# The experts' second bias: from a TensorE matmul to rows on all partitions, weighed and added by VectorE

## The diff under test

The second bias comes as 128 rows: each of the two experts' rows of 256 is spread by DMA over 64 partitions, two transfers a pair in place of one, into a tile of 128 partitions. VectorE multiplies the tile by the tokens' weights one pair ahead, and the weighing becomes (PSUM x weight) + tile. The bias's matmul goes, and the first matmul of each group starts its accumulation. The refill of the bias now waits for the weighing of the pair that used the buffer before. `pair_of` and its setup on GpSimd go too.

```diff
-        b2_s = [x_flat[0:2, 2048 + n * D:2048 + (n + 1) * D] for n in range(4)]
-        b2_s += [yr[0:2, 3072 + n * D:3072 + (n + 1) * D] for n in range(2)]
+        b2_s = [x_flat[:, 2048 + n * D:2048 + (n + 1) * D] for n in range(4)]
+        b2_s += [yr[:, 3072 + n * D:3072 + (n + 1) * D] for n in range(2)]
...
+            def second_bias(u, p):
+
+                for e in range(2):
+                    sp.dma_start(b2_s[u][CAP * e:CAP * (e + 1), :],
+                                 b2[p][e:e + 1, :].to_broadcast([CAP, D])).then_inc(b_ring[u].s, 16)
...
             for u in range(RING):
                 if u not in (1, 2, 3):
                     weights(u, u, first=(u > 0))
-                sp.dma_start(b2_s[u], b2[u]).then_inc(b_ring[u].s, 16)
+                second_bias(u, u)
             weights(RING, NP - 1)
...
                     sp.wait_ge(y2m.s, y2m.now((r - 1) * RING + u, 1))
                     weights(u, r * RING + u, first=False)
-                    sp.dma_start(b2_s[u], b2[r * RING + u]).then_inc(b_ring[u].s, 16)
+                    sp.wait_ge(yws.s, (r - 1) * RING + u + 3)
+                    second_bias(u, r * RING + u)
...
+            def weigh_bias(p, u, r):
+                dve.wait_ge(b_ring[u].s, b_ring[u].now(r, 2))
+                dve.tensor_scalar(b2_s[u], b2_s[u], wcol[:, bass.ds(p, 1)], None, ALU.mult)\
+                    .then_inc(bws, 1)
+
             def weigh(p, u, free):
+                dve.wait_ge(bws, p + 1)
                 dve.wait_ge(y2m.s, y2m.now(p, 1))
                 if free is not None:
                     dve.wait_ge(*free)
-                dve.tensor_scalar(ye[u % RING], bank(5 + u % 2)[:, 0:D], wcol[:, bass.ds(p, 1)],
-                                  None, ALU.mult).then_inc(yws.s, 1)
+                dve.scalar_tensor_tensor(ye[u % RING], bank(5 + u % 2)[:, 0:D],
+                                         wcol[:, bass.ds(p, 1)], b2_s[u], ALU.mult, ALU.add)\
+                    .then_inc(yws.s, 1)
...
                     second_half(p + 1)
                     weigh(p, u, (scattered[u % 2], 16 * (3 * r + u // 2 - 2)))
                     hidden_bias(p + 1)
+                    weigh_bias(p + 1, (u + 1) % RING, r + (u + 1) // RING)
...
-                pe.wait_ge(b_ring[u].s, b_ring[u].now(r, 1))
...
-                pe.matmul(y[:, 0:D], pair_of, b2_s[u], start=True, stop=False,
-                          skip_group_check=True)
                 for sl in range(S):
...
-                                           w2_of[v][:, e, sl, m, :], start=False,
+                                           w2_of[v][:, e, sl, m, :], start=(m == 0),
```

More of the change, by code:

```diff
@@ L276, in build @@
         b1_s = yr[:, 2048:2432].rearrange("p (e c a) -> p e c a", e=NP, a=2)
-        pair_of = yr[0:2, 2432:2560]
         HB = x_flat[:, 0:1024]
         hb = x_flat[:, 1024:2048]
-        b2_s = [x_flat[0:2, 2048 + n * D:2048 + (n + 1) * D] for n in range(4)]
-        b2_s += [yr[0:2, 3072 + n * D:3072 + (n + 1) * D] for n in range(2)]
+        b2_s = [x_flat[:, 2048 + n * D:2048 + (n + 1) * D] for n in range(4)]
+        b2_s += [yr[:, 3072 + n * D:3072 + (n + 1) * D] for n in range(2)]
         flat = [m[:, :, :].rearrange("p k n -> p (k n)") for m in (wkv_s, wq_s, wo_s)] + [row]
@@ L387, in build @@
         w2_ring = [signal(f"w2_ring{n}", 1, 16) for n in range(RING + 1)]
-        b_ring = [signal(f"b_ring{n}", 1, 16) for n in range(RING)]
+        b_ring = [signal(f"b_ring{n}", 2, 16) for n in range(RING)]
         gix = signal("gix", 1)
@@ L419, in build @@
         offs = sem("offs")
+        bws = sem("bws")
         SHIFTED, CHOSEN, TOPK = 36, 47, 53
@@ L591, in _ @@
             for g in w1_ring + w2_ring + b_ring:
-                sp.sem_inc(g.s, 16)
+                sp.sem_inc(g.s, g.per * g.unit)
+            def second_bias(u, p):
+                for e in range(2):
+                    sp.dma_start(b2_s[u][CAP * e:CAP * (e + 1), :],
+                                 b2[p][e:e + 1, :].to_broadcast([CAP, D])).then_inc(b_ring[u].s, 16)
             sp.wait_ge(lge.s, lge.now(B - 1, 1))
@@ L614, in _ @@
             refill(NP // RING - 1, range(RING - 1))
-            sp.wait_ge(y2m.s, y2m.now(NP - RING - 1, 1))
-            sp.dma_start(b2_s[RING - 1], b2[NP - 1]).then_inc(b_ring[RING - 1].s, 16)
+            sp.wait_ge(yws.s, NP - RING + 2)
+            second_bias(RING - 1, NP - 1)
             sp.wait_ge(scattered[1], 16 * APART // 2)
@@ L763, in _ @@
             pool.memset(off[64:P, :], float(B * T)).then_inc(offs, 1)
[L764 to L767, removed]
             pool.wait_ge(topk, TOPK)
@@ L1173, in _ @@
             then(dve.tensor_copy(icol, icf))
-            dve.wait_ge(offs, 4)
+            dve.wait_ge(offs, 2)
             then(dve.tensor_scalar(jcf, icf, off, None, ALU.add))
@@ L1213, in _ @@
             hidden_bias(0)
+            weigh_bias(0, 0, 0)
             for u in range(RING):
@@ L1216, in _ @@
                 hidden_bias(u + 1)
+                weigh_bias(u + 1, (u + 1) % RING, (u + 1) // RING)
                 weigh(u, u, None)
@@ L1231, in _ @@
                     hidden_bias(p + 1)
+                    weigh_bias(p + 1, u + 1, NP // RING - 1)
                 if u >= RING - B:
@@ L1867, in join_part @@
                                  skip_group_check=True)
-            pe.wait_ge(offs, 4)
             tokens(0, 0, 0)
```

## The program it belongs to

```python
cap = int(CAP_FACTOR * T / E)                    # 1.5 * 2048 / 48 = 64
vals, idx = jax.lax.top_k(logits.T, cap)
w = jax.nn.softmax(vals, axis=-1)
xg = xf[idx]
h = jax.nn.gelu(jnp.einsum('ecd,esdm->ecsm', xg, W1) + b1[:, None], approximate=False)
y = jnp.einsum('ecsm,esmk->ecsk', h, W2) + b2[:, None]
y = y.reshape(E, cap, D) * w[..., None]
out = jnp.zeros_like(xf).at[idx.reshape(-1)].add(y.reshape(-1, D))
```

## Where the time went without the edit

| | |
|---|---|
| median of 3 runs | 717.75 us (717.19 to 718.52) |
| the profiled execution's own time | 715.91 us |
| its span in the profile | 713.8 us |
| TensorE matmul busy | 595.8 us (83%) |
| VectorE busy | 361.1 us (51%) |
| GpSimd busy | 193.0 us (27%) |
| moved by DMA | 120.69 MB, mean 169 GB/s |

### Its profile

The page is one execution under the profiler, slowest core; times in us unless marked ns, Lnnn a source line. Parts: engine busy times, 40 slices in busy tenths (PEclk is TensorE's granted clock), DMA queues, the critical chain, the costliest instruction groups (busy, mean ns, idle before and its releaser), DMA issues.

```text
span 713.8 us, 11692 instructions
## 1 busy us (share of the span) xinstructions
PE 595.8 (83%) x3966; PEld 346.4 (49%) x3966; DVE 361.1 (51%) x791; ACT 276.8 (39%) x456; POOL 193.0 (27%) x251
## 2 busy tenths in 40 slices
PE   3799999999979888999999988720099999999945
PEld 2557667574845445565555554310045545545522
DVE  4673534143166765675687565159623334334435
ACT  3142241404127655667666566110033333333203
POOL 2251403131121131122123223010134444443224
PEclk9899999999969999999999999865589999999976
DMA  7794000010522322152233461048069999998755
GB/s 238 253 377 154 2 0 0 0 60 1 169 77 79 133 87 91 63 187 78 75 105 132 148 191 74 0 170 371 7 212 382 396 398 394 404 397 289 185 165 217
DMA packets 41159, 120.69 MB, mean 169 GB/s; under 512 B 3697, under 2 KB 25889, under 8 KB 38049
## 3 DMA queue, kind: packets, MB, share of 16 engines
q1 hardware_dynamic: 35536, 113.17, 43.1%
q0 software_dynamic: 4608, 6.29, 4.3%
q10 hardware_dynamic: 976, 0.73, 0.4%
HBM read 96.07 MB, written 22.02 MB: 165 GB/s over the span
## 4 chain that ended last, share of the span: by engine, by line
PE 70%; DVE 13%; issue 5%; ACT 5%; DMA 5%; POOL 1%; SPq 0%; ACTq 0%; DVEq 0%; POOLq 0%
PE PS L1824 12%; PE PS L1534 7%; PE PS L1543 6%; PE PS L1687 5%; PE PS L1618 4%; PE PS L1700 4%; PE PS L1856 4%; PE PS L1659 4%; PE PS L1837 3%; DVE Mx L1022 3%; PE PS L1505 2%; PE PS L1610 2%; PE PS L1522 2%; PE PS L1850 2%; PE PS L1655 2%
## 5 line engine op out<-in xcount | busy, mean ns | idle before, releaser
L1022 DVE TENSOR_REDUCE Mx<-PS 128x1 f32<-128x384 f32 (+3 forms) x176 | 102.9, 635 | 53.0 <-PE PS L1659 52.6
L1371 ACT ACTIVATE arena<-PS 128x512 f32<-128x512 f32 (+1 forms) x176 | 90.7, 560 | 46.5 <-PE PS L1687 45.0
L742 POOL TENSOR_SCALAR_AFFINE_SELECT arena<-arena 128x512 f32<-128x512 f32 x64 | 40.8, 637 | 178.9 <-ACT arena L1371 178.9
L1687 PE MATMUL PS<-arena 99*128 99x512 bf16 (+3 forms) x256 | 62.9, 308 | 11.6 <-ACT arena L1371 9.5
L1659 PE MATMUL PS<-arena 96*128 96x128 bf16 (+3 forms) x256 | 63.5, 307 | 0.0
L1534 PE MATMUL PS<-arena 128*128 128x512 f32 x128 | 56.1, 593 | 3.2 <-ACT arena L1286 1.6
L1543 PE MATMUL PS<-arena 128*128 128x256 f32 x256 | 55.9, 379 | 0.0
L1443 ACT ACTIVATE X<-X 128x512 f32<-128x512 f32 x48 | 29.4, 630 | 62.0 <-DVE X L1192 62.0
L1543 PEld LDWEIGHTS PS<-arena 128*128 128x128 f32 x256 | 48.6, 190 | 6.6
L1185 DVE COPY X<-PS 128x512 f32<-128x512 f32 x24 | 16.6, 692 | 68.9 <-PE PS L1824 68.9
L1700 PE MATMUL PS<-arena 128*32 128x128 f32 (+3 forms) x512 | 48.5, 449 | 1.1 <-POOL arena L742 1.0
(11 more groups left out here) (205 smaller groups left out, 1013.4 us busy)
## 6 DMA issues: line engine op xcount, KB each, us to landing
ring_a<-experts SPq DMA_DIRECT2D x12, 2048.0 KB, 15.8
arena<-experts SPq DMA_DIRECT2D x12, 2048.0 KB, 17.6
ring_a<-experts SPq DMA_DIRECT2D x12, 512.0 KB, 12.2
sums<-zrow SPq DMA_DIRECT2D x3, 2048.0 KB, 20.4
arena<-pieces SPq DMA_DIRECT2D x32, 192.0 KB
arena<-experts SPq DMA_DIRECT2D x12, 512.0 KB, 14.3
arena<-pieces SPq DMA_DIRECT2D x32, 128.0 KB
pieces<-arena SPq DMA_DIRECT2D x4, 768.0 KB, 3.7
```

What stands on the lines that cost most here:

```text
L742: pool.affine_select(out=pb[j % 2][:, :, 0:P], in_=pb[j % 2][:, :, 0:P], compare_op=ALU.is_ge, fill=0.0, base=0, pattern=[[0, GH], [1, P]] ...
L1022: dve.tensor_reduce(Mx[:, g % 2, i, heads[0]:heads[-1] + 1], bank(score_banks[(g * NSH + u) % 3])[:, 0:len(heads) * w] .rearrange("p (h n) ...
L1371: act.activation(pb[j % 2][:, heads[0]:heads[-1] + 1, 0:w], bank(exp_banks[(g * NSH + n) % 2])[:, 0:len(heads) * w] .rearrange("p (h n) -> ...
L1687: mm = pe.matmul(bank(exp_banks[(g * NSH + n) % 2])[:, a * w:(a + 1) * w], KTs[0:SX, g * GH + h, j * P:(j + 1) * P], QTs[0:SX, g * GH + h, ...
```

## Expected

TensorE was taken to pace the expert stage, with DMA engines already full. Removing 24 x 0.62 = 14.9 us, less 4 to 12 lost waiting for weights, was said to leave about 8 us: 710 us, range 702 to 717.

## Measured

The edit cost 0.67% of the run time.

The kernel after takes 721.22 us (median of 20 runs) against 717.47 us before (median of 20): ratio 1.0067, 95% interval 1.0045 to 1.0089. It is slower, by less than 1%. The ratio is that of the fast runs, which leaves out one of the 20 (729.31 us). The profiled execution has a span of 717.6 us against 713.8.

What follows compares the result with a forecast made beforehand.

Steps and rivals of the forecast that it cites:

- The change takes 0.62 us from TensorE in each pair, 14.9 us in all if nothing else takes over: Expert stage: dropping the second bias's matmul shortens TensorE's 6.68 us a pair by 0.62 us, over 24 pairs.
- VectorE can carry it: Expert stage: VectorE, busy 7.39 of 20 us, has room for the pre-weighing, which comes ahead of nothing urgent.
- TensorE meets a wait for weights late in the stage: Late expert stage: a faster TensorE asks for weights that full DMA engines can't bring faster; 4 to 12 us lost.
- The last weights land near 650 us; the copies cost 0.33 to 0.85 us a pair and push them to 656 to 664 us, so 4 to 12 of the 14.9 us are lost: Last of 17 refilled pairs: bias transfers delay weights by 6 to 14 us, while unhindered TensorE wants them at 652.
- the 13.6 us that TensorE could have gained by then: Hidden matmul of the last refilled pair: unhindered TensorE would want its weights 22 x 0.62 = 13.6 us earlier.
- the range of the price: DMA time of the bias's spread copies in the expert stage: 0.33 to 0.85 us a pair.
- Its lower end: Bias copies priced by bytes: 131 KB a pair at 398 GB/s, 0.33 us.
- The upper end: Bias copies priced by the indirect queue's packet time: 107 ns each, eight per engine, 0.85 us a pair.
- The sum itself: Whole kernel: of 14.9 us gained, some 4 to 12 are lost; the middle was said to leave about 8 us.
- Scatters may take a little more: End of the expert stage: scatters slower behind fuller queues may take a little more of the gain; no size given.
- The way to the other side that the prediction named: Broadcast packets cost over 1 us a pair and delay scatters; last weights and sums come later, about 722 us; slower 0.10.

## Looking back

### Why the prediction was wrong

The forecast was a gain of about 8 us, to 710 us; measured were 721.22 us, 3.75 us more than before (717.47).

The main cause: spreading the bias over 128 partitions by two transfers of 64 partitions each, in the queue that brings the experts' weights. With these copies alone, TensorE's matmul kept, the kernel took 721.2 us against 716.5; with all of the change but one row fetched in place of 64 it took 710.3 us. The copies cost about 10 us and eat the whole gain. Half of that is the time of their bytes. The other half is a lower rate of the DMA engines, and it went away both when one transfer wrote all 128 partitions and when the copies went to another queue.

- "The change takes 0.62 us from TensorE in each pair, 14.9 us in all if nothing else takes over": right for the step. A pair went from 6.68 to 6.06 us, for as long as weights were there. But even without the copies only 6.2 us of the 14.9 came out (710.3 against 716.5): from pair 20 of 24 on TensorE waited for weights, so that by pair 22 it had gained 10.0 us, and the last scatter only 6.7, both counted from the first matmul of the stage.
- "VectorE can carry it": right. All of VectorE's new work is in the run with one row, the fastest.
- "TensorE meets a wait for weights late in the stage": right in kind, but the wait came earlier and was longer than forecast. It came at pair 15 of 24, and from pair 16 on a pair took 7.98 us.
- "The last weights land near 650 us; the copies cost 0.33 to 0.85 us a pair and push them to 656 to 664 us, so 4 to 12 of the 14.9 us are lost": this step failed, by the sizes of its terms. Before the change the last refilled weights, those of pair 22, had landed at 654.1 us, 4 us later than put down. The copies cost 0.66 us a pair, 11.2 us in all, by the time from SyncE's first refill to the matmul of pair 22 (142.4 us, and 131.2 with one row in place of 64): inside the range, above its middle of 10. So the weights landed at 665.05 us, and the matmul of pair 22 started at 665.1, as before (665.5): none of the 13.6 us that TensorE could have gained by then was left. That the range of the price held is luck. Its lower end was the bytes at the rate of before, as if the rate stood; it did not: from 560 to 640 us the engines fell from 392 to 406 GB/s to 377 to 380, equally busy. With one transfer of the same bytes to all 128 partitions they moved 388 to 396, and the price was 0.34 us. The upper end came from the packets of another queue, which have nothing to do with this fall.
- The sum itself: of 14.9 us, less the middle loss of 8, 6.9 are left and not "about 8", a slip of 1 us.
- "Scatters may take a little more": this step failed too, it was given no size. From pair 19 on each scatter waits for the one ahead. Before, the engines had room from 652 us, and the scatters followed VectorE; after, they were full to 676, and one scatter came up to 10.9 us after the other. The last rows were weighed 0.7 us earlier than before (681.62 against 682.32), and their scatter started 4.15 us later (687.72 against 683.57). That is the loss beyond the lost gain; the span grew by 3.8 us.

The way to the other side that the prediction named was copies of over 1 us a pair and a delayed chain of scatters, at about 722 us; it was given a chance of 10%. Its time came true, and of its two conditions the delayed scatters and the late weights; the price of a copy did not, at 0.66 us. What spoke for it stood in the trace of the kernel before: the engines were full (a DMA share of 1.03 to 1.04) while TensorE took 6.68 us a pair, and the first weights of pairs 12 to 20 landed 7.28 us apart. The engines were already the slower side, and only weights fetched ahead hid it.

The Trainium skill bears on the transfers: "DMA: Bandwidth & Descriptors", section "Rules for kernel authors", says that two transfers to separate halves of the partitions bring nothing and that one of 128 partitions should be used. The runs agree: over the run with one row, one transfer cost 0.34 us a pair and two transfers to halves cost 0.66. The Trainium skill's "SBUF — State Buffer", section "Door 1: The DMA port swizzle", explains that DMA bandwidth depends on how many of SBUF's 16 ports the partitions reach, and that bit 6 of a partition's number picks the half of the ports. No run here looks at the ports themselves.

The Trainium skill's "DMA: Bandwidth & Descriptors", section "Rules for kernel authors", also says that spreading transfers over SyncE's, ScalarE's and GpSimd's queues does not help bandwidth. Here it did: with the same copies issued by ScalarE the rate in the window from 580 to 600 us was 392 GB/s in place of 377, and the kernel took 712.6 us in place of 721.2. The measurement decides.

What stays open is why transfers into half of the partitions lower the rate in the weights' queue and not beside it, and what lies between the 716.6 us with one transfer and the 712.6 with ScalarE's queue.

### What to carry to other kernels

- Where the DMA share is at 1 and the consumer doesn't wait yet, ask how far the consumer runs on a stock of earlier fetches. A faster consumer uses up the stock and then runs at the rate of the engines.
- Spreading 2 KB to 131 KB to spare one matmul of 0.62 us is a bad trade beside full engines. If it must be, write all 128 partitions in one transfer, or issue it on another queue than the large stream; measure which.
- Transfers that wait for each other in a chain (here the accumulating scatters) pay for every microsecond by which a bulk stream ends later.

### What the runs showed that I had not expected

- The rate of the 16 engines depends on the shape of small transfers in the stream: from 560 to 640 us 131 KB a pair in two halves lowered it from 392 to 406 GB/s to 371 to 380; as one transfer it stayed at 388 to 396. The weights' own packets of 16 KB took 652 to 662 ns in place of 619. The DMA share was 1.02 to 1.06 in all of these, so it did not show the fall.
- The issuing engine can be held long after the rate has fallen: SyncE's issue of two bias transfers grew from 1.18 to 6.96 us. With the copies alone the rate was at 371 GB/s from 560 us on, and the issue still took 1.15 us at 597.44.
- TensorE's clock fell in the waits: after an idle of 2.10 us the hidden matmuls of pair 17 took 5.35 us in place of 3.65, and after 2.02 us those of pair 20 again. The mean granted clock of the windows from 620 to 660 was 0.91, between the two levels of 1.2 and 2.4 GHz; before it was 1.00 there.
